# GAT of a graph network: one pipeline over groups of 32 edge tiles in place of three stages, and self loops added per node

**Trace summary.** The page is one execution under the profiler, slowest core; times in us unless marked ns, Lnnn a source line. Parts: engine busy times, 40 slices in busy tenths (PEclk is TensorE's granted clock), DMA queues, the critical chain, the costliest instruction groups (busy, mean ns, idle before and its releaser), DMA issues. The chain is left out here.

```text
span 6063.3 us, 90242 instructions
## 1 busy us (share of the span) xinstructions
PE 3961.3 (65%) x20114; PEld 3037.3 (50%) x20115; DVE 3866.5 (64%) x7719; ACT 1489.6 (25%) x4239; POOL 2923.7 (48%) x2976
## 2 busy tenths in 40 slices
PE   0110789999999999999964011688888888881220
PEld 0110456666666666666643010677777777770220
DVE  8993479999999999999967997211111111115447
ACT  6110322322232323232214311311111111110220
POOL 0001057777777777777730000277777777770110
PEclk9655899999999999999977555577777777775555
DMA  1006156666666666666663000323333333362116
GB/s 56 0 0 113 70 170 194 196 195 194 194 194 194 195 195 194 194 194 194 195 135 101 0 0 19 74 78 84 85 85 87 87 87 85 80 69 52 46 42 216
DMA packets 373027, 703.82 MB, mean 116 GB/s; under 512 B 104663, under 2 KB 238910, under 8 KB 366058
## 3 DMA queue, kind: packets, MB, share of 16 engines
q0 software_dynamic: 172512, 450.15, 29.6%
q1 hardware_dynamic: 193442, 246.72, 13.0%
q10 hardware_dynamic: 7020, 6.40, 0.3%
HBM read 618.17 MB, written 84.85 MB: 116 GB/s over the span
## 5 line engine op out<-in xcount | busy, mean ns | idle before, releaser
L935 POOL DMA_INDIRECT edge_kv<-kv_rows,edge_slot x1664 | 1641.8, 987 | 677.8 <-issue 401.3
L1556 POOL DMA_INDIRECT gat_score_rows<-gat_table,gat_score_slot x1200 | 1190.0, 992 | 519.2 <-issue 365.4
L982 PE MATMUL edge_ps_acc<-edge_kv,edge_hot 128*128 128x264 f32 x3328 | 909.3, 396 | 128.1 <-DVE edge_kv L1149 127.3
L973 PE MATMUL edge_ps_q<-att_q_sb,edge_hot_t 128*128 x3332 | 950.8, 408 | 14.1 <-DVE edge_kv L1080 7.3
L982 PEld LDWEIGHTS edge_ps_acc<-edge_kv,edge_hot 128*128 128x128 f32 x3328 | 610.9, 191 | 262.7 <-issue 153.4
L1617 DVE TENSOR_TENSOR gat_score_y_sb<-gat_score_ps,gat_score_B 128x256 f32<-128x256 f32 x200 | 84.5, 422 | 1030.6 <-PE gat_score_ps L1580 1030.6
L973 PEld LDWEIGHTS edge_ps_q<-att_q_sb,edge_hot_t 128*128 128x128 f32 x3332 | 569.3, 190 | 153.9 <-issue 34.8
L1032 ACT ACTIVATE edge_hot_t<-edge_ps_h 128x256 f32<-128x256 f32 x834 | 320.2, 384 | 1284.0 <-PE edge_ps_h L965 1233.2
L1080 DVE TENSOR_TENSOR edge_kv<-edge_kv,edge_ps_q 128x512 f32<-128x512 f32 x832 | 565.3, 680 | 23.6 <-DMA edge_kv<-kv_rows,edge_slot 15.7
L1149 DVE TENSOR_TENSOR edge_kv<-edge_kv 128x512 f32<-128x512 f32 x832 | 568.7, 684 | 3.2 <-ACT edge_kv L1058 3.2
L1086 DVE TENSOR_REDUCE edge_s_tile<-edge_kv 128x16 f32<-128x512 f32 x832 | 563.9, 678 | 0.0
(11 more groups left out here) (385 smaller groups left out, 4747.8 us busy)
## 6 DMA issues: line engine op xcount, KB each, us to landing
gat_score_hot<-gat_lo_line SPq DMA_DIRECT2D x50, 1536.0 KB
edge_kv<-kv_rows,edge_slot POOLq DMA_INDIRECT x1664, 3.7
expert_out<-gat_score_y_sb SPq DMA_DIRECT2D x50, 512.0 KB
gat_y_in<-expert_out SPq DMA_DIRECT2D x50, 512.0 KB, 4.9
gat_score_rows<-gat_table,gat_score_slot POOLq DMA_INDIRECT x1200
kv_rows<-proj_rows SPq DMA_DIRECT2D x49, 256.0 KB
gat_kept<-gat_score_rows SPq DMA_DIRECT2D x50, 240.0 KB
gat_sum_rows<-gat_kept SPq DMA_DIRECT2D x50, 240.0 KB, 2.5
```

The source lines that it names most:

```text
L935: e.indirect_dma_start(out=kv[:, k, x, 0:2 * D], out_offset=None, in_=kv_rows, in_offset=bass.IndirectOffsetOnAxis(ap=slot[h][:, i * STEP ...
L973: i = t.matmul(ps_q[j % 2][:, x * D:(x + 1) * D], hot_t[j % 2][:, x * P:(x + 1) * P], q_sb[:, b, :], start=True, stop=True)
L982: i = t.matmul(ps_acc[(j - LAG - 1) % 2][:, 0:A], hot[(j + 1) % 2][:, x * P:(x + 1) * P], kv[:, ring, x, D:2 * D + HEADS], start=x == 0, s ...
L1556: e.indirect_dma_start(out=rows[h][:, j, :], out_offset=None, in_=table, in_offset=bass.IndirectOffsetOnAxis(ap=slot[h][:, j:j + 1], axis= ...
```

**Old kernel.**

| what | us |
|---|---|
| median of three runs (6059.62 to 6061.96) | 6059.81 |
| the profiled execution's own time | 6065.04 |
| its span | 6063.3 |
| PE busy | 3961.3 (65%) |
| VectorE (DVE) busy | 3866.5 (64%) |
| POOL busy | 2923.7 (48%) |
| ScalarE (ACT) busy | 1489.6 (25%) |

**Computes.**

```python
h = (x_flat @ W_gat).reshape(M, HEADS, NUM_EXPERTS)      # 4 heads, 4 experts
src = jnp.concatenate([edge_index[0], loops])
dst = jnp.concatenate([edge_index[1], loops])
a_src = (h * att_src).sum(-1)
a_dst = (h * att_dst).sum(-1)
e = jax.nn.leaky_relu(a_src[src] + a_dst[dst], negative_slope=0.2)
e_max = jax.ops.segment_max(e, dst, num_segments=M)
ee = jnp.exp(e - e_max[dst])
denom = jax.ops.segment_sum(ee, dst, num_segments=M)
alpha = ee / (denom[dst] + 1e-16)
agg = jax.ops.segment_sum(h[src] * alpha[:, :, None], dst, num_segments=M).reshape(M, HEADS * NUM_EXPERTS) + b_gat
scores = _layernorm(agg, ln_gamma, ln_beta).reshape(M, HEADS, NUM_EXPERTS).mean(1)
topk_s, topk_i = jax.lax.top_k(scores, 2)
w = jax.nn.softmax(topk_s, axis=-1)
for ei in range(NUM_EXPERTS):
    g = jnp.where(topk_i == ei, w, 0.0).sum(-1)
    hh = jax.nn.gelu(x @ W1[ei] + b1[ei], approximate=False)
    out = out + g[..., None] * (hh @ W2[ei] + b2[ei])
```

**Patch.** The self loops leave the list; it is sorted with 131,072 places in place of 262,144, and a block is padded to one tile: 1088 tiles. A new stage prepares, for each tile and head, where a segment begins (cuts and flags). One pipeline then goes through 34 groups of 32 tiles: gathers, scores, a softmax with a running maximum carried from group to group, the weighted sums, and 6 of the 196 expert units (one expert for one block of nodes) in each group. The one-hots that bring scores to the edges are bf16, with the scores in three bf16 parts. VectorE adds the sums of each tile to the block's sums, in fp32. A self loop is added per node in the routing, from a sum that is carried along with the others. x is loaded again for the last stage. The diff, cut to its core:

```diff
+GTH, WIDE_G = 32, 24
...
-ATT = Edges("att", 200000, 2048, 13, 128)
-GAT = Edges("gat", 131072 + BLOCKS * P, 2048, 12, 100)
...
+ATT = Edges("att", 200000, 2048, 13, 128, STEP)
+GAT = Edges("gat", 131072, 1024, 17, 64, 1)
...
-def segment_softmax(nc, c, g, heads, scores, key_line, probs):
...
+def prepare_gat(nc, c, g, idx, item_block, key_pad, cuts, flags, shape):
...
+                for i in range(3):
+                    s.dma_start(win[:, :, i, :], key_pad[i * P:i * P + g.pos].rearrange("(c t p) -> t c p", t=T, p=P)).then_inc(loaded, 16)
+                s.wait_ge(cut_made, 5)
+                for h in range(GH):
+                    s.dma_start(cuts.rearrange("(c t h) e -> h t c e", t=T, h=GH)[h], cut[:]).then_inc(stored, 16)
+                s.dma_start(flags.rearrange("k (c t) -> t k c", t=T), flag[:], allow_slow_non_contiguous=True).then_inc(stored, 16)
...
-def gat_scores_and_experts(nc, c, g, idx, lo_line, item_block, table, a_dst, kept_rows, scores, xT_all, w1, b1, w2, b2, y):
...
+def gat_edges(nc, c, g, idx, lo, lo_line, cuts, flags, shape, item_block, records, split, xT_all, w1, b1, w2, b2, y, acc):
...
+    G = g.slots // GTH
+    HALF = GTH // 2
+    PARTS = 3
+    WPS = 6
+    PAIR = 3
+    UNITS = QB * EX
+    SP2 = 2 * GH
+    QUADS = GTH // 4
...
+                def step(s, h, rnd):
+                    if not live(s):
+                        return
+                    e.wait_ge(slotted, s + 1)
+                    if later(s, 2):
+                        e.wait_ge(weighted, s - 1)
+                    e.sem_inc(issued, 1)
+                    for j in range(GTH):
+                        e.indirect_dma_start(out=rows[h][:, j, :], out_offset=None, in_=records,
+                                             in_offset=bass.IndirectOffsetOnAxis(ap=slot[h][:, j:j + 1], axis=0)).then_inc(got[h], 16)
...
+                def expand(s, h, half, blocks):
+                    if half == 0:
+                        t.wait_ge(hotted, s + 1)
+                    if later(s, 1) or half:
+                        t.wait_ge(reduced, s * 2 + half)
+                    for j in range(HALF):
+                        at = (half * HALF + j) * P
+                        i = t.matmul(ps_d[:, j * SP2 * PARTS:(j + 1) * SP2 * PARTS], hot_t[h][:, at:at + P], split[:, blocks[j], :], start=True, stop=True)
+                    i.then_inc(expanded, 1)
+
+                def quad(s, h, k):
+
+                    if k == 0:
+                        t.wait_ge(parted, s + 1)
+                        t.wait_ge(quadded, s + 1)
+                        t.wait_ge(halved, s * 2 + 2)
+                    if later(s, 1) or k >= 2:
+                        t.wait_ge(joined, s * QUADS + k - 1)
+                    for j in range(4):
+                        i = t.matmul(ps_acc[k % 2][:, j * PARTS * WIDE_G:(j + 1) * PARTS * WIDE_G], hot[h][:, k, :, j],
+                                     part[h][:, k * 4 + j].rearrange("p a f -> p (a f)"), start=True, stop=True)
+                    i.then_inc(summed, 1)
+
+                def step(s, h, rnd):
+                    a = live(s)
+                    b = not isinstance(s, int) or s >= 1
+                    u = s * WPS
+                    base = rnd * PAIR
+                    o = h * WPS
+
+                    def pair_of(i, n0=None, n1=None):
+
+                        found = up(u + i + 1, base, o + i + 1, n0)
+                        return found + down(u + i, o + i, n1)
+                    if a:
+                        at = s * GTH
+                        found = pair_of(0, at, at + 8)
+                        expand(s, h, 0, found)
+                        found = pair_of(1, at + HALF, at + HALF + 8)
+                        expand(s, h, 1, found)
+                        up(u + 3, base, o + 3)
+                    if b:
+                        quad(s - 1, 1 - h, 0)
+                        quad(s - 1, 1 - h, 1)
+                    if a:
+                        down(u + 2, o + 2)
+                        t.wait_ge(scored, s + 1)
+                        if later(s, 2):
+                            t.wait_ge(levelled, s - 1)
+                        t.transpose(ps_s[:, 0:P], s_tile[:].rearrange("p t h -> p (t h)"), c["ident"][:]).then_inc(turned, 1)
+                    if b:
+                        quad(s - 1, 1 - h, 2)
+                        quad(s - 1, 1 - h, 3)
+                    if a:
+                        up(u + 4, base, o + 4)
+                        t.wait_ge(ended, s + 1)
+                        t.matmul(ps_spot, shape["pick"][:], spot[:].rearrange("p s t -> p (s t)"), start=True, stop=True).then_inc(rowed, 1)
+                    if b:
+                        quad(s - 1, 1 - h, 4)
+                        quad(s - 1, 1 - h, 5)
+                    if a:
+                        down(u + 3, o + 3)
+                        t.wait_ge(chained, s + 1)
+                        t.matmul(ps_side, shape["send"][:], carry[:].rearrange("h s t -> h (s t)"), start=True, stop=True).then_inc(sided, 1)
+                    if b:
+                        quad(s - 1, 1 - h, 6)
+                        quad(s - 1, 1 - h, 7)
+                    if a:
+                        pair_of(4)
+                        t.wait_ge(softened, s + 1)
+                        t.wait_ge(eased, s * 2 + 2)
+                        t.matmul(ps_ease, ones[:], eases[:], start=True, stop=True).then_inc(spread, 1)
+                        t.transpose(ps_m, back, c["ident"][:]).then_inc(turned_m, 1)
+                        pair_of(5)
+                t.wait_ge(w_loaded, 64 * EX)
+                t.wait_ge(made, 4)
+                up(0, 0, 0)
+                steps(t, step)
 
...
+                def step(s, h, rnd):
+                    if not live(s):
+                        return
+                    u = s * WPS
+                    o = h * WPS
+                    for i in (1, 2, 3, 4):
+                        gelu(u + i, o + i)
+                    a.wait_ge(chained, s + 1)
+                    if later(s, 1):
+                        a.wait_ge(spread, s)
+                    a.activation(ease[:], first[:, 2:3], ACT.Exp).then_inc(eased, 1)
+                    a.wait_ge(eased, s * 2 + 1)
+                    a.activation(eases[:], c["ident"][0:GH, 0:GH], ACT.Copy, scale=ease[:, 0:1]).then_inc(eased, 1)
+                    gelu(u + 5, o + 5)
+                    a.wait_ge(spread, s + 1)
+                    if later(s, 1):
+                        if later(s, 2):
+                            a.wait_ge(rescaled, s - 1)
+                        a.wait_ge(turned_m, s + 1)
+                        a.activation(other[:], held[1 - h][:], ACT.Identity, scale=-1.0, bias=one[:, 0:1]).then_inc(lifted, 1)
+                        a.wait_ge(lifted, s)
+                        a.activation(scale[:], ps_ease, ACT.Identity, scale=held[1 - h][:, 0:1], bias=other[:, 0:1]).then_inc(levelled, 1)
+                    a.wait_ge(hotted, s + 1)
+                    a.activation(held[h][:], hot_t[h][:, GTH * P - 1:GTH * P], ACT.Copy).then_inc(kept, 1)
+                    a.wait_ge(shifted, s + 1)
+                    a.activation(pq[:], z[:], ACT.Exp).then_inc(raised, 1)
+                    gelu(u + 6, o + 6)
+                    a.wait_ge(weighted, s + 1)
+                    if later(s, 1):
+                        a.wait_ge(summed, s * QUADS)
+                    a.activation(part[h][:, :, 0, :], w[:], ACT.Copy).then_inc(halved, 1)
+                    a.wait_ge(lessened, s + 1)
+                    a.activation(part[h][:, :, 1, :], left[:], ACT.Copy).then_inc(halved, 1)
+                    if not isinstance(s, int) or s + 2 < G:
+                        put_slot(h, s + 2)
...
+                def multiply(s, h):
+                    v.wait_ge(raised, s + 1)
+                    if later(s, 1):
+                        v.wait_ge(halved, s * 2)
+                    v.tensor_tensor(w[:, :, 0:F].rearrange("p t (h e) -> p t h e", e=EX), rows[h][:, :, 0:F].rearrange("p t (h e) -> p t h e", e=EX),
+                                    pq[:, 0].unsqueeze(3).to_broadcast([P, GTH, GH, EX]), ALU.mult)
+                    v.tensor_copy(w[:, :, F:F + GH], pq[:, 0])
+                    v.tensor_tensor(w[:, :, F + GH:WIDE_G], pq[:, 0], pq[:, 1], ALU.mult).then_inc(weighted, 1)
...
+                def add(s, k):
+                    blocks = list(table(nc, DVE, item_block, s * GTH + k * 4, 4, BLOCKS - 1))
+                    v.wait_ge(summed, s * QUADS + k + 1)
+                    v.tensor_reduce(whole[k % 2][:], ps_acc[k % 2][:, 0:4 * PARTS * WIDE_G].rearrange("p (t a f) -> p t f a", t=4, a=PARTS), AX.X, ALU.add).then_inc(joined, 1)
+                    if k == 0 and later(s, 1):
+                        v.wait_ge(levelled, s)
+                        v.wait_ge(copied, s * GTH)
+                        v.tensor_copy(scales[:, 0:F].rearrange("p (h e) -> p h e", e=EX), scale[:].unsqueeze(2).to_broadcast([P, GH, EX]))
```

(166 more changed lines are left out.)

704 lines of the change are left out of this document (339 added, 365 removed).

**After the run.** Run time went down by 10.9%.

The kernel takes 5395.98 us (median of four runs, 5386.16 to 5409.02) in place of 6059.72 (four runs as well): a ratio of 0.8906, with a 95% interval of 0.8891 to 0.8921. The profiled execution took 5409.02 us, and its span is 5407.2 us; before, the span was 6063.3.

The account below looks back on a forecast made before the run. Gathers (40 us a group), PE (37) and VectorE (about 35) were all near the limit, with 43 us a group likeliest. 6060 - 525 - 185 + 62 = about 5410 us, 8 times in 10 between 5280 and 5610.

Parts of the forecast that it names:

- The softmax and the sum stage: Old GAT stages of 120 us and 330 us, forecast to go, their work spread into the new pipeline.
- The sort: Sort stage: half as many numbers, 592 instructions instead of 662, 440 us to become about 255, 185 saved.
- The pace of a group: Time of one of the new pipeline's 34 groups: 43 us taken as likeliest.
- three limits near 40 us: In each pipeline group: gathers 40 us, PE 37 us, VectorE about 35 us.
- PE's products: PE's work in a group: 6 expert units of 4.9 us plus about 8 us of small products, 37 us.
- VectorE's work: VectorE's work in a group: about 35 us, with the group's 32 chained additions.
- 3 us of waiting for one another: In a group, engines wait for one another in order; 43 us likeliest against gathers of 40 us.
- The gathers' floor: POOL's gathers in the pipeline: one every 1.25 us, 1088 in all, a floor of 1355 us, 40 us a group.
- Preparation and unpacking: Added work before the pipeline: cuts and flags some 40 us, a longer unpacking 12 us.
- x loaded again: Before the experts' outputs are combined, x is loaded again: 10 us added.
- The pipeline: 34 groups and a drain of 50 us: about 1510 us for what took 1585 + 120 + 330.

**Why the prediction was right.**

**The main cause.** The softmax and the sum stage, 448 us by themselves, have no time of their own any more: their work runs in a pipeline that needs 1.41 us a tile (1533.5 us for 1088 tiles), where the old score stage alone needed 1.33 (1591 us for 1200 tiles). Worked out from the stages of the two traces, 112 tiles fewer are worth 149 us at the old price, the two stages 448 us, and the dearer tile takes 91 back: 506 us together. The sort of half as many numbers gives 213 more, the new preparation and the longer routing (at its end VectorE now waits 11.2 us for x) take about 65 back; the spans of the two profiled executions differ by 656 us and the medians by 664. This split is arithmetic on the two traces; no run undid the tile count, the merging or the sort alone.

**The pace of a group (32 tiles), 43 us forecast, about 43.4 measured.** The forecast called three limits near 40 us (POOL's gathers, PE's products, VectorE's work) and 3 us of waiting for one another. The profiled execution has 43.8 us a group; it lies 13 us above the median of its kernel, which leaves about 43.4 there (an estimate). Runs that left out gathers, or VectorE's additions of a tile's sums to its block, show two limits that stand almost level:

| time of a group, us (median of the kernel) | all 32 additions | 8 of 32 additions |
|---|---|---|
| all 32 gathers | about 43.4 (5396 us) | 42.9 (5366 us) |
| 16 of 32 gathers | 42.4 (5370 us) | 35.0 (5106 us) |

Without half of the gathers a group falls by about 1.0 us, without three quarters of VectorE's additions by 0.5, without both by 8.4. (Of the 30 us that the additions alone are worth to the kernel, 15 lie behind the last group's scores.) So the gathers hold a group at 42.9 us, the chain through VectorE's queue holds it at 42.4, and the two together cost about 43.4. Neither alone is worth much while the other stands. In the changed kernel the chain comes last by a little: POOL waited 31 times for the list of the next rows, which ScalarE copies at a group's end (45.7 us in all), and VectorE four times for gathered rows (17.8 us).

**The gathers' floor was set too low.** The forecast took 1.25 us a gather, 40 us a group, from two gathers of the old score stage. That stage as a whole already had more:

```profile
L1556 POOL DMA_INDIRECT gat_score_rows<-gat_table,gat_score_slot x1200 | 1190.0, 992 | 519.2 <-issue 365.4 <-SPq L1490 153.8
```

1190.0 + 365.4 us for 1200 gathers are 1.30 us each (the 153.8 us are one wait before the first), or 41.5 us for 32. In the new pipeline with fewer additions POOL issued without a stand, and a gather took 1.34 us in the mean: those beside VectorE's wide instructions last 1.4 to 2.0 us in the group that was read, up to 2.9 in the stage, in place of 0.94. A group's floor is 42.9 us. That 43 us came out so near is in part luck: the floor was 2.9 us higher than forecast, and what the engines' waiting for one another adds to it about 0.5 us and not 3.

**VectorE's work was sized wrong, and still VectorE sets the chain.** Forecast were about 35 us of work a group; busy are 24. But its instructions stand in one order and depend on one another: from a group's scores to its parts they fill 33 us with short gaps, with eight loads of block numbers and 32 additions that follow each other at 0.29 us for 0.185 us of work. In the other 11 us it mostly waits for PE. Taking 24 additions out of the run with half of the gathers shortened a group by 7.4 us, about as much as they occupy (7 us); leaving out half of the first of PE's two products of every expert unit there, 3.7 us of its busy time a group, gave 0.9 us.

**PE was sized right, but it alone isn't the limit.** 37 us were forecast, and it is busy 37 to 38 us a group at a granted clock of 0.81. It is a link of the chain, in the 11 us of a group in which VectorE waits for it. But most of its own waits for VectorE's sums are covered: with half of the gathers, and each two sums taken out of PSUM before either was added to its block, its wait for them fell by 3 us a group and the group by 1.0 us. With half of the first product left out the granted clock between 4000 and 4900 us was 0.76 in place of 0.85, and a matmul of the second product took 521 ns in place of 449, so that products at the lower of the two levels (1.2 and 2.4 GHz) took up a part of the gain. How much PE's work is worth at an unchanged clock, no run shows.

**The other terms.** The sort was forecast to save 185 us and saved 213: the instruction of 256 elements takes 419 ns, as read off (0.42 us), but the stage went from 453 to 240 us, and not from 440 to 255. Preparation and unpacking together were forecast at 52 us and cost 56; x loaded again was forecast at 10, and VectorE waits 11.2 us for it. The pipeline came out 23 us longer than forecast in the profiled execution, which itself is 13 us above the median. The errors of the sort (28 us more saved) and of the pipeline pull against each other, so that 5410 us met 5396 more closely than its terms deserve.

**What stays open.** Why the two limits together cost about 0.5 us more than the higher of them wasn't settled. With the lists of the next rows (the slots) put in place early POOL no longer stood, the group came to 43.1 us in the trace, all of it gathers and their issue, and the median, 5391.9 us, can't be told from the changed kernel's 5395.98.

**What to carry to other kernels.**

When stages become one pipeline, write down for each engine both its busy time and its longest stretch of instructions without a gap in a round: here VectorE was busy 24 us of 44, and its queue held the chain at 42.4 us, almost level with POOL's gathers. Many small chained instructions count at their spacing (0.29 us), not at their duration (0.185 us). Before an effort goes into the engine that looks like the limit, take work from two of them at once: one at a time gave about 1.0 and 0.5 us a group here, both gave 8.4. And read the price of an instruction from its whole stage, not from two undisturbed ones: 1.30 us in place of 1.25 was there to be read before the change.

**What the runs showed of the hardware.**

Gathers issued by POOL take 0.94 us and 0.30 us of issue, and last longer beside VectorE's wide instructions: 1.47 to 1.57 us beside a comparison of one SBUF operand with a per-partition scalar (1.29 us, bf16, 4096 elements), 2.00 us beside one with two SBUF operands (2.28 us), and 1.39 and 1.57 us beside two subtractions of two SBUF operands (0.96 us each). With all gathers and a quarter of the additions, the three beside two-operand instructions ended 0.81 to 0.82 us behind them (at 4427.58, 4430.53 and 4432.40, where VectorE's ended at 4426.77, 4429.72 and 4431.58), as if they had stood until then. With half of the gathers, when POOL stands still during the comparisons, a gather took 946 ns in the mean, against 1035 with all of them: about 3 us in 32. The Trainium skill, "SBUF — State Buffer", section "Who interferes with whom", says that a VectorE instruction in a mode that takes two ports, or with two SBUF inputs while a GpSimd instruction reads SBUF, holds ports that GpSimd also needs, and that the later of the two waits until the other has ended. The traces agree for the wide two-operand instructions, at 0.4 to 1.1 us a gather; whether the one-operand comparison runs in a mode of two ports, no row shows. Beside the additions of 128x24, which have two SBUF operands as well, a gather kept 0.95 us in the changed kernel (at 4446.97).
